# Graph layers and a mixture of 64 experts: two light experts in one tile of 128 slots

### What does this kernel compute?

```python
def _L0_ffn_ref(x, gate_w, w1, w3, w2, sw1, sw3, sw2):   # E 64, K 2, D 512, H 256, CAP 1024
    xf = x.reshape(-1, d)
    scores = jax.nn.sigmoid(xf @ gate_w.T)
    top_scores, top_idx = jax.lax.top_k(scores, K)
    top_scores = top_scores / (top_scores.sum(-1, keepdims=True) + 1e-20) * ROUTE_SCALE
    flat_e = top_idx.reshape(-1)
    oh = jax.nn.one_hot(flat_e, E, dtype=jnp.int32)
    pos = jnp.take_along_axis(jnp.cumsum(oh, axis=0), flat_e[:, None], axis=1)[:, 0] - 1
    buf = jnp.zeros((E, CAP, d)).at[flat_e, pos].set(jnp.repeat(xf, K, axis=0), mode='drop')
    h = jax.nn.silu(jnp.einsum('ecd,edh->ech', buf, w1)) * jnp.einsum('ecd,edh->ech', buf, w3)
    y = jnp.einsum('ech,ehd->ecd', h, w2)
    y_pairs = y[flat_e, pos]                             # 0 where pos >= CAP
    routed = (y_pairs.reshape(-1, K, d) * top_scores[..., None]).sum(axis=1)
    shared = jax.nn.silu(xf @ sw1) * (xf @ sw3) @ sw2
    return shared + routed

x = x + _L0_gnn_ref(_layernorm(x), ...)                  # four graph layers
x = x + _L0_ffn_ref(_layernorm(x)[None], ...)[0]
```

### What does the change do?

The six first experts and the eight with most tokens of the other 58 keep a tile of 128 slots; the other 50 share 25 tiles, two experts in each, 64 slots for each. Expert lists, slot tables, token tables and a gate table are made on chip: one-hot matrices of slot in tile (`within`) and of tile (`oftok`, `ofgate`) are multiplied on TensorE. Weight slots grow from four to five, their order inside changes, and the first five experts are loaded during the first graph layer. The shared expert is cut into 20 up pieces (256 tokens) and 10 down pieces, of which 9 stay ahead of the experts and 21 follow one pair each. Results are multiplied by the gate at their copy, scattered by an indirect DMA to row 2 x token + choice, and read back in order by ten plain loads. The spare loop now serves light experts over 64 tokens too; it has 30 turns, before 19.

```diff
-XOVER = (N * KX - 1) // P
-XT = NX + XOVER
-WR = 4
+WR = 5
+XB = 4
+NS, NV = 6, 8
+LIGHT = NX - NS - NV
+NPAIR = LIGHT // 2
+NTILE = NS + NV + NPAIR
+XOVER = (N * KX - NV * (P // 2 + 1)) // (P // 2 + 1)
+XT = NTILE + XOVER
+ORDER = list(range(NS))
+for g in range(NV):
+    ORDER += [NS + NV + 3 * g, NS + NV + 3 * g + 1, NS + NV + 3 * g + 2, NS + g]
+ORDER += list(range(NS + NV + 3 * NV, NTILE))
+SN = 2 * P
+EARLY = 9
+UNITS = [("up", u) for u in range(EARLY, SUP)] + [("down", t) for t in range(NT)]
...
# weights
-        w13 = sb("w13", [P, WR, KC, 2, HX])
+        [w13] = inside(w13_, [(P, (WR, 2, KC, HX), F32)])
+        [y2] = inside(w13_, [(P, (NT, KX, D), F32)])
+                if l == 0:
+                    for e in range(WR):
+                        sp.wait_ge(s_hin, 1 + 2 * e)
+                        load_expert(e, e, s_w[e])
+            sp.wait_ge(s_eid, 1)
+            def next_expert(j, k):
+                sp.wait_ge(s_g2, j - WR + 1)
+                e = sp.value_load(eidI[0:1, 0, bass.ds(j, 1)], min_val=0, max_val=NX - 1)
+                load_expert(e, k, s_w[k])
...
# GpSimd: the table's scatter and the gathers at the end go, results are scattered
-            for k in range(KX):
-                for t in range(NT):
-                    pool.indirect_dma_start(tok_dram, bass.IndirectOffsetOnAxis(ap=tabx[0:n, k, t:t + 1], axis=0),
-                                            tokid[0:n, t:t + 1], None).then_inc(s_scx, 16)
-            for u in range(KX * NT):
-                at_least(pool, s_fa2, u - RING + 1)
-                pool.indirect_dma_start(ring[0:n, u % RING, :], None, y_dram, ...slotx...)
+            def results(i):
+                pool.wait_ge(s_yc, i + 1)
+                pool.indirect_dma_start(y_dram, bass.IndirectOffsetOnAxis(ap=scaT[:, ORDER[i]:ORDER[i] + 1], axis=0),
+                                        ysb[:, i % XB, :], None).then_inc(s_ys[i % XB], 16)
...
# VectorE: matrices for the tables
+            for k in range(KX):
+                chain.mark(V.tensor_tensor(within[:, k, :, :], lane..., lo[:, k, :]..., ALU.is_equal))
+                chain(V.tensor_tensor(ofgate[:, k, :, :], lane[:, 0:XT]..., hi[:, k, :]..., ALU.is_equal))
+                V.tensor_tensor(oftok[:, k, :, :], ofgate[:, k, :, :], vtok[:, k, :]..., ALU.mult).then_inc(s_slm, 1)
...
# TensorE: tables, then tiles of one or two experts
+            for k in range(KX):
+                pe.wait_ge(s_slm, k + 1)
+                for t in range(NT):
+                    last = T.matmul(ps[:, 0, 0:XT], within[:, k, t, :], oftok[:, k, t, :], start=k + t == 0, ...)
+            def up(i, ks):
+                m = P // len(ks)
                 for c in range(KC):
-                    last = T.matmul(ps[:, 2 + k % 2, :], xeT[:, k % 2, c, :], w13[:, k, c, :, :]...)
+                    for h, k in enumerate(ks):
+                        last = T.matmul(ps[h * m:(h + 1) * m, 2 + i, :].rearrange("p (a n) -> p a n", a=2),
+                                        xeT[:, i, c, h * m:(h + 1) * m], w13[:, k, :, c, :], start=c == 0, stop=c == KC - 1)
+            for i in range(NTILE):
+                pe.wait_ge(s_xt, i + 1)
+                for j in LOADS[i]:
+                    pe.wait_ge(s_w[j % WR], (j // WR + 1) * 48)
+                up(i % 2, [j % WR for j in LOADS[i]]).then_inc(s_g1, 1)
+                if i + 1 < NTILE:
+                    turned(i + 1)
+                if i >= 1:
+                    downed(i - 1)
+                turn_h(i % 2).then_inc(s_th, 1)
+                if i in AFTER:
+                    kind, u = AFTER[i]
+                    shared_up(u) or shared_down(u)        # by kind
...
# the end
+            for t in range(NT):
+                sp.dma_start(y2[0:n, t, :, :], y_dram[KX * t * P:KX * (t * P + n), :]...).then_inc(s_yl[t], 16)
-                last = V.scalar_tensor_tensor(xs[0:n, t, :], ring[0:n, u % RING, :], gate[0:n, k, t:t + 1], xs[0:n, t, :], ...)
+                V.tensor_tensor(xs[0:n, t, :], xs[0:n, t, :], y2[0:n, t, 0, :], ALU.add).then_inc(s_fa2, 1)
+                V.tensor_tensor(xs[0:n, t, :], xs[0:n, t, :], y2[0:n, t, 1, :], ALU.add).then_inc(s_fa, 1)
```

More of the change, by code:

```diff
@@ L67 @@
 SCALE = 2.5
-XOVER = (N * KX - 1) // P
-XT = NX + XOVER
 XC = HX // P
-WR = 4
+WR = 5
[3 more added lines that the diff above has]
+NPAIR = LIGHT // 2
+assert LIGHT == 2 * NPAIR
+NTILE = NS + NV + NPAIR
[5 more added lines that the diff above has]
+ORDER += list(range(NS + NV + 3 * NV, NTILE))
+assert sorted(ORDER) == list(range(NTILE))
+PERIOD = 7
+LAST_PAIRS = 2 * (NPAIR - 3 * NV)
+LOADS = []
+for tile in ORDER:
+    n = 1 if tile < NS + NV else 2
+    LOADS.append(list(range(sum(len(x) for x in LOADS), sum(len(x) for x in LOADS) + n)))
+assert LOADS[-1][-1] == NX - 1 and NS + PERIOD * NV + LAST_PAIRS == NX
+SN = 2 * P
+SUP = HB * KC
+EARLY = 9
+UNITS = [("up", u) for u in range(EARLY, SUP)] + [("down", t) for t in range(NT)]
+AFTER = {}
+for i, tile in enumerate(ORDER):
+    if tile >= NS + NV and len(AFTER) < len(UNITS):
+        AFTER[i] = UNITS[len(AFTER)]
+assert len(AFTER) == len(UNITS)
 WARM = 22
-EARLY = 4
+DUMMY = KX * NP
 def fill_of(b, c=None):
@@ L238, in build @@
         cntx = sb("cntx", [P, NX])
+        keys = sb("keys", [P, NX])
+        most = sb("most", [P, 8])
+        heavy = sb("heavy", [P, NX])
+        light = sb("light", [P, NX])
+        hrank = sb("hrank", [P, NX])
+        lrank = sb("lrank", [P, NX])
+        begin = sb("begin", [P, NX])
+        caps = sb("caps", [P, NX])
+        code = sb("code", [P, NX])
+        tmpx = sb("tmpx", [P, NX])
         ovn = sb("ovn", [P, NX])
@@ L241, in build @@
         ovs = sb("ovs", [P, NX])
-        b128 = sb("b128", [P, NX])
         bdif = sb("bdif", [P, NX])
+        ecol = sb("ecol", [P, 2])
+        eidI = sb("eidI", [1, 2, NX], I32)
+        later = sb("later", [P, NX])
+        pidx = sb("pidx", [P, 1])
+        spare = sb("spare", [P, XT])
         sel = sb("sel", [P, KX, NT])
@@ L311, in build @@
         s_og = [sem(f"all_gathered{l}") for l in range(L)]
[L312 to L319, removed]
+        s_oi = sem("all_index")
+        s_oy = sem("all_summed")
+        s_om = sem("all_message")
+        s_ou = sem("all_used")
+        s_oh = sem("all_aggregate")
+        s_ot = sem("all_filled")
+        s_or = sem("all_read")
+        s_ob = sem("all_stats")
         s_pc = sem("pool_constants")
@@ L345, in build @@
         s_sod = sem("shared_added")
-        s_ic = sem("expert_indices")
         s_w = [sem(f"expert_weights{k}") for k in range(WR)]
-        s_xg = [sem(f"tokens_gathered{k}") for k in range(WR)]
+        s_xg = [sem(f"tokens_gathered{k}") for k in range(XB)]
         s_tx = sem("x_turned")
@@ L366, in build @@
         s_vd = sem("over_dve")
-        s_vs = sem("over_y_stored")
-        s_yg = [sem(f"y_gathered{k}") for k in range(RING)]
+        s_vs = sem("over_y_scattered")
+        s_yl = [sem(f"y_loaded{t}") for t in range(NT)]
+        s_fa2 = sem("y_added")
         s_fa = sem("combined")
-        s_fa2 = sem("y_added")
         s_out = sem("out_stored")
@@ L507, in _ @@
                                     pattern=[[0, 1]], channel_multiplier=-1).then_inc(s_fc, 1)
-            nc.gpsimd.iota(tokid[:, :], [[P, NT]], base=0, channel_multiplier=1).then_inc(s_fc, 1)
+            for made, steps, first, per in ((vtok[:, :, :], [[1, KX], [KX * P, NT]], 1, KX), (later[:, :], [[-1, NX]], NX - 1, 0),
+                                            (pidx[:, :], [[0, 1]], 0, 1), (spare[:, :], [[P, XT]], DUMMY + 1, 1)):
+                nc.gpsimd.iota(made, steps, base=first, channel_multiplier=per,
+                               allow_small_or_imprecise_dtypes=True).then_inc(s_fc, 1)
             nc.gpsimd.memset(h1T[:, :, N:NP], 0.0).then_inc(s_fc, 1)
@@ L560, in _, with tokens @@
[L560 to L565, removed]
+            pool.wait_ge(s_tok, 1)
+            pool.wait_ge(s_xnw, 16 * NT)
+            def tokens(i):
+                at_least(pool, s_tx, i - XB + 1)
+                pool.indirect_dma_start(xe[:, i % XB, :], None, xn_dram,
+                                        bass.IndirectOffsetOnAxis(ap=tokI[:, ORDER[i]:ORDER[i] + 1], axis=0)
+                                        ).then_inc(s_xg[i % XB], 16)
@@ new lines, in results @@
+            def results(i):
+                pool.wait_ge(s_yc, i + 1)
+                pool.indirect_dma_start(y_dram, bass.IndirectOffsetOnAxis(ap=scaT[:, ORDER[i]:ORDER[i] + 1], axis=0),
+                                        ysb[:, i % XB, :], None).then_inc(s_ys[i % XB], 16)
+            for i in range(XB):
+                tokens(i)
+            for i in range(NTILE):
+                if i + XB < NTILE:
+                    tokens(i + XB)
+                results(i)
+            pool.wait_ge(s_eid, 1)
@@ L724, in _ @@
+            turned(0)
+            for i in range(NTILE):
+                sigmoid(i)
+                if i + 1 < NTILE:
```

(177 more changed lines are left out.)

485 lines of the change are left out of this document (188 added, 297 removed).

### What does the profiler show before the change?

How to read it: one execution, slowest core, us unless ns; L and a number is a source line. 1 busy time by engine, 2 the same in 40 slices (tenths; PEclk the granted TensorE clock), 3 DMA queues, 4 the chain that set the end, 5 groups by cost and what they waited for, 6 DMA issues and landing times.

```text
span 1576.7 us, 15788 instructions
## 1 busy us (share of the span) xinstructions
PE 1415.6 (90%) x4752; PEld 618.6 (39%) x4757; DVE 903.9 (57%) x1943; ACT 613.0 (39%) x1084; POOL 718.7 (46%) x819
## 2 busy tenths in 40 slices
PE   1899999689999789999968999999999999999995
PEld 0133335123335313333522333558744555555542
DVE  5888873587885378888358888475422222222224
ACT  2555553355555155555335555411112222222220
POOL 4777750577772177776057777200511221221105
PEclk9999999899999899999989999999999999999997
DMA  7777762677773377776267777419039999999976
GB/s 255 215 209 209 209 174 81 201 210 201 208 209 118 134 200 208 207 208 191 75 192 210 209 209 209 140 71 368 9 111 348 354 358 360 361 354 362 360 266 202
DMA packets 166154, 345.85 MB, mean 219 GB/s; under 512 B 18154, under 2 KB 89070, under 8 KB 165316
## 3 DMA queue, kind: packets, MB, share of 16 engines
q0 software_dynamic: 57600, 186.58, 40.6%
q1 hardware_dynamic: 107188, 155.83, 28.1%
q10 hardware_dynamic: 1296, 2.56, 0.5%
HBM read 307.43 MB, written 37.48 MB: 219 GB/s over the span
## 4 chain that ended last, share of the span: by engine, by line
PE 66%; DMA 16%; POOL 5%; DVE 5%; issue 3%; ACT 3%; SPq 0%; DVEq 0%; POOLq 0%
PE ps L1125 16%; DMA flight<-x_rows,idxT 14%; PE ps L1244 14%; PE ps L1110 10%; PE ps L1186 9%; PE ps L1256 7%; POOL flight L523 5%; PE ps L1213 4%; DVE flight L825 3%; ACT flight L621 3%; PE ps L1238 2%; PE ps L1098 1%; DMA flight<-expert_rows,slotx 1%; PE ps L1250 1%; PE ps L1232 1%
## 5 line engine op out<-in xcount | busy, mean ns | idle before, releaser
L523 POOL DMA_INDIRECT flight<-x_rows,idxT x628 | 594.3, 946 | 382.4 <-DMA x_rows<-hin 183.7
L1125 PE MATMUL ps<-flight,mixed 128*64 128x512 f32 x1864 | 584.0, 621 | 103.9 <-ACT flight L621 97.4
L825 DVE SCALAR_TENSOR_TENSOR flight<-ps,wT,flight 128x512 f32<-128x512 f32 x628 | 470.7, 750 | 161.9 <-DMA flight<-x_rows,idxT 151.2
L621 ACT ACTIVATE flight<-flight 128x512 f32<-128x512 f32 x628 | 383.8, 627 | 285.2 <-DVE flight L825 284.4
L1125 PEld LDWEIGHTS ps<-flight,mixed 128*64 128x64 f32 x1864 | 131.6, 137 | 492.9 <-ACT flight L621 393.7
L1244 PE MATMUL ps<-w,turned 128*128 128x512 f32 x512 | 230.4, 593 | 0.6 <-issue 0.6
L817 DVE TENSOR_SCALAR mixed<-lane,dloc 128x64 f32<-128x64 f32 (+1 forms) x628 | 205.9, 328 | 0.0
L1110 PE MATMUL ps<-turned,w1s 128*128 128x256 f32 (+1 forms) x640 | 154.7, 388 | 2.9 <-issue 2.9
L1018 DVE TENSOR_TENSOR turned<-turned,ps 128x256 f32<-128x256 f32 x64 | 27.0, 422 | 208.7 <-ACT turned L698 208.7
L1110 PEld LDWEIGHTS ps<-turned,w1s 128*128 128x128 f32 x640 | 117.3, 192 | 65.9 <-issue 55.5
L1186 PE MATMUL ps<-w2s,hidden_ 128*128 128x512 f32 x320 | 138.3, 593 | 0.8 <-issue 0.7
(11 more groups left out here) (173 smaller groups left out, 881.5 us busy)
## 6 DMA issues: line engine op xcount, KB each, us to landing
w<-in_L_ffn_w SPq DMA_DIRECT2D x128, 512.0 KB, 6.9
w2e<-in_L_ffn_w SPq DMA_DIRECT2D x64, 512.0 KB, 8.6
expert_rows<-turned SPq DMA_DIRECT2D x64, 256.0 KB, 8.6
x_rows<-hin SPq DMA_DIRECT2D x40, 256.0 KB, 2.0
flight<-x_rows,idxT POOLq DMA_INDIRECT x628, 3.7
expert_rows<-zeros_h SPq DMA_DIRECT2D x1, 4864.0 KB, 21.0
w1s<-in_L_gnn_W SPq DMA_DIRECT2D x4, 1024.0 KB, 7.0
w2s<-in_L_gnn_W SPq DMA_DIRECT2D x4, 1024.0 KB, 5.8
```

Of the source, the lines that this page charges most:

```text
L523: pool.indirect_dma_start(ring[:, k, :], None, xb_dram, bass.IndirectOffsetOnAxis(ap=idxT[:, SEQ[q]:SEQ[q] + 1], axis=0)).then_inc(s_g[k], 16)
L621: nc.scalar.activation(ring[:, k, :], ring[:, k, :], ACT.Relu).then_inc(s_m, 1)
L825: V.scalar_tensor_tensor(ring[:, k, :], ps[:, EDGE, :], wT[:, SEQ[q]:SEQ[q] + 1], ring[:, k, :], ALU.mult, ALU.add).then_inc(s_y, 1)
L1125: last = T.matmul(ps[a:a + H, w // 2 % ACC, :], oneh[:, k, at:at + H], ring[:, k, :], start=q == FIRST_OF[w], stop=q == LAST_OF[w], skip_g ...
```

### How long did it take before?

| | before |
|---|---|
| median of three runs | 1579.28 us |
| profiled execution | 1578.62 us, span 1576.7 us |
| granted TensorE clock, mean | 0.982 |
| PE, DVE, ACT, POOL busy | 90%, 57%, 39%, 46% |
| bytes moved | 345.85 MB, 219 GB/s over the span |
| PE busy, 1120 to 1480 us | 358.47 of 360 us |
| PE busy, 1480 to 1577 us | 76.77 of 97 us |

### Faster or slower?

Run time went up by 0.97%.

The kernel became slower: 1594.09 us (median of five runs, 1590.39 to 1597.81) against 1579.28 us. The ratio is 1.0097, with a 95% interval of 1.0079 to 1.0114. The profiled execution took 1594.09 us, its span 1592.1 us.

| stretch | before, us | after, us | difference |
|---|---|---|---|
| graph layers, to the first store of normalised tokens | 1059.2 | 1065.4 | +6.2 |
| from there to the first expert product | 100.7 | 65.2 | -35.5 |
| first expert product to the end of the last down product | 377.0 | 433.0 | +56.0 |
| from there to the end | 39.8 | 28.5 | -11.3 |

What follows compares the result with a forecast made beforehand. TensorE was taken to bound the experts before (375 us); after, 300 us of TensorE work against 317 us of bytes. First product 1130, singles 35, eight periods 320, last pair 9, tail 22: near 1515; predicted 1514 us, range 1475 to 1548.

Steps and rivals of the forecast that it cites:

- a pair costs TensorE what one expert costs: Experts' stage: two half-width experts run side by side in one bank, so each tile takes 5.85 us.
- The first expert product: Start of the experts' stage: about 1130 us, with less shared work ahead and about 20 us of table work added.
- The six singles: Experts' stage: six tiles of one expert each, 35 us together.
- the estimate of 40 us for a period of three pairs and a single: Experts' stage: 40 us a period (36 us by bytes), eight periods 320 us.
- The mechanism was named: Five weight slots: the next pair's second expert is requested after the previous down product and lands some 7 us later.
- The tail: End of the kernel: about 22 us instead of 36, as linear loads replace twenty gathers behind each other.
- The last pair: End of the experts' stage: the final tile of two experts takes 9 us.
- The danger named as the strongest: Spare loop: a light expert over 64 tokens, 30 turns at some 12 us, about 1870 us; any slowdown over 0.2% had 0.06.
- The alternative, that the DMA engines were at their limit: Experts' stage, follow-up rival: DMA gives at most 270 GB/s, so a sixth slot stays within 15 us of 1594; no chance given.

### Why was the prediction wrong?

It foresaw a kernel 65 us faster, and the measured one is 15 us slower. The main cause: with five weight slots a pair that runs and a pair that drains hold four, so TensorE waits for weights 77.8 us in 18 waits and runs slower behind all but one of them. With one weight slot more, and nothing else changed, these waits fall to 10.7 us and the kernel takes 1499.4 us instead of 1594.1 us.

Point by point:

- The forecast that a pair costs TensorE what one expert costs was nearly right. Sixteen half-width up products took 3.65 us, eight full ones 3.60 us; with the weight loads behind the first five left out, a whole pair took 6.2 to 6.6 us instead of 5.85 us, and a period of three pairs, a single and three shared pieces 35.7 us at full clock, where the forecast's own rows give 33.7 us (four times 5.85 and three times 3.44).
- The first expert product was forecast at 1130 us and came at 1130.6 us, which was luck, since two errors cancelled in it: the graph layers had become 6 us longer, of which the forecast knew nothing, and the stretch in front of the products was shorter by as much. With the first five experts' loads put back behind the store of the normalised tokens, the feed-forward part started 6.4 us earlier and the kernel took 1583.8 us.
- The six singles, forecast at 35 us, took 34.8 us.
- The step that failed is the estimate of 40 us for a period of three pairs and a single. It took 48.5 us, and eight of them make 68 us of the error. The mechanism was named, that the next pair's second expert can be requested only after the previous down product and lands some 7 us later, but it was mis-sized: 40 us is 4 us over the 36 us that the bytes take and 6 us over TensorE's 33.7 us, and no wait beyond this one and no slower product stands in the forecast. The runs showed three things in its place. First, in one such period, from the end of the down product to the start of the products that need the load there were 9.1 us (1230.32 to 1239.38 us): 1.7 us until the last of the three loads was issued, 7.1 us until it landed. Secondly there are two such waits in a period, 5.2 and 3.7 us of idle time: the pair behind the single waits as well, for a load that was issued behind another one and took 9.2 us. Thirdly, behind the 17 waits of 2.2 to 7.8 us the up products take 5.1 to 6.6 us instead of 3.65, at a mean granted clock of 0.88 in that stage; with TensorE kept busy ahead of 16 pairs by products on zeros 15 of them took 3.65 us, and the kernel 1575.9 us. Against the run without the later loads the eight periods are 112.4 us longer; 77.8 us of that are the waits and 34.6 us TensorE's longer busy time (310.1 against 275.5 us).
- The tail was forecast at 22 us instead of 36 and took 28.5 us. Part of that is where the count starts: the 36 us run from the first gather at the end (1540.40 us), and from the end of the last down product, as the 28.5 us do, the kernel before took 39.8 us. On the chain of waits the last of the ten loads took 12.3 us from issue to landing, and the last adds and the store of the output follow it.
- The last pair, forecast at 9 us, took 10.3 us, since its up products ran slowly (5.73 us); with the later loads left out it took 8.3 us.

In sum: 1130.6 + 34.8 + 387.9 + 10.3 + 28.5 = 1592.1 us, the span. The forecast's terms add up to 1516 us. Had the periods taken the 36.4 us of the six-slot kernel, they would have come to 291 us and the span to about 1496 us.

The danger named as the strongest, that a light expert holds over 64 tokens and the spare loop runs, did not occur: the up products are 512, as 14 singles of 8 and 25 pairs of 16 need. Since the loop was not entered, its price of some 12 us a turn stays unmeasured. The real danger stood in the sum itself as a small term.

Would more bandwidth have helped? The alternative, that the DMA engines were at their limit, is ruled out: they moved 245 to 273 GB/s with five slots and 358 to 364 GB/s with six. With six slots both engines are nearly full through the first seven periods (TensorE busy 250.5 of 254.5 us, DMA share 0.96); leaving out the later loads shortens these by only 0.6 us each. In the last period, which holds no shared piece, the loads are the limit: 36.9 us with them, 25.5 us without.

### What carries over to other kernels?

When a tile starts to take two buffers instead of one, count the slots again: one set that runs, one that drains and one that is loaded, here six, or the transfer engines stand still although the work waits for them. Price a wait as the whole way from release to use, with issue and queue and with the slower products behind it, and go through a full period for each place where it can occur; a mechanism that is named and priced at its best case is not priced. When a load is moved to an early stage because the DMA engines have room there on the mean, look at what that stage waits for.

### What did the runs show of the hardware?

- A wait on TensorE can cost more than its length: behind an idle time of 5.22 us the up products took 2.0 us more. Of the 18 waits the one of 0.89 us left them at 3.65 us, and behind the 17 of 2.2 to 7.8 us they took 5.1 to 6.6 us. The extra did not follow the length: 6.62 us behind 3.24 us, 5.45 us behind 5.39 us. The mean granted clock of the stage was 0.88 to 0.89 with the waits, 1.00 with the later loads left out and 0.99 with the waits filled by bfloat16 products on zeros. The timeline of the changed kernel's last pair, behind 5.81 us of idle time, shows the clock rise from the lower of its two levels, 1.2 GHz, to 2.4 GHz, in the weight loads of one run of products (start us, us):

```profile
1555.01 0.27 PEld L1341 LDWEIGHTS ps<-w_,hin_ 128*64 128x64 f32 x2 [0.59 <-issue]
1555.86 0.27 PEld L1341 LDWEIGHTS ps<-w_,hin_ 128*64 128x64 f32 x2 [0.59 <-issue]
...
1557.54 0.16 PEld L1341 LDWEIGHTS ps<-w_,hin_ 128*64 128x64 f32 x2 [0.56 <-issue]
1557.97 0.16 PEld L1341 LDWEIGHTS ps<-w_,hin_ 128*64 128x64 f32 x2 [0.27 <-issue]
```

  The first two come 0.85 us apart, and the last two 0.43 us apart. Filling the gaps won 18 us here. The Trainium skill, "TensorE: Matmul & The Clock Gate", section "HAM oscillation — how this bites in real kernels", describes a loop whose wait for a DMA at each turn is long enough to lower the clock, so that each turn starts at the lower one. The trace agrees for 17 of the 18 waits, with up products of 5.1 to 6.6 us behind them.
- Two half-width products in the two halves of a bank overlap nearly completely, 3.65 against 3.60 us, with float32 and 512 columns. The Trainium skill, "TensorE: Matmul & The Clock Gate", section "Part 3: Packing small matmuls — row/col tiling", says that small products placed in different tiles of the array run at the same time. The trace agrees, with the 3.65 us above.
- Five loads of 1.5 MB, one every 41 us, lengthened a layer of 157 gathers by 7.5 us, although the DMA share of that layer was only 0.71 with them (0.67 without): on the chain of waits the gathers issued right behind a load took 7.4 to 8.7 us and the others, apart from the layer's first, 3.4 to 4.2 us, and VectorE waited 49.4 us for gathers with the loads and 37.8 us without.
